# Recurrent-attention-FFN kernel: the residual's maximum is spread over the partitions by an identity product, and the pool engine's squares wait for step four

## The diff under test

The store and the load of the maxima are gone. VectorE multiplies a 128x128 identity by the column of maxima (`spread`), TensorE multiplies this by a matrix of 1/128, so each partition holds all 128 maxima over 128, and VectorE reduces that row from PSUM; the constant `MIX_TOP` takes the factor 128. The product stands in TensorE's order between the third and the fourth tile of the hidden projection; the bound moves in VectorE's order ahead of the fourth hidden tile and of the window's first new state. The identity is made once through memory. The pool engine's four squares of each window wait for the low half of the state of the fourth step. In the last two windows the product stands inside the gate and the condition. Eleven products whose result is not used stand at the start of TensorE's program, and the bound of the mixing weights moves from the setup into the first window.

```diff
-MIX_TOP = 2.0 ** 15 / (4.0 * ROOT_D)
+MIX_TOP = 2.0 ** 15 / (4.0 * ROOT_D * P)
...
-            def spread_peak(n):
-                sp.wait_ge(peak_done, n)
-                sp.dma_start(peak_rows, peak[:, :]).then_inc(peak_out, 16)
-                sp.wait_ge(peak_out, 16 * n)
-                sp.dma_start(peaks[:, :], peak_rows.rearrange("p o -> o p").broadcast_to([P, P])).then_inc(peak_in, 16)
+            def make_identity():
+                square = ident_cells[0:P * P].rearrange("(p q) -> p q", p=P)
+                diagonal = ident_cells.rearrange("(p q) -> p q", q=P + 1)[:, 0:1]
+                sp.wait_ge(ident_zero, 1)
+                sp.dma_start(square, spread[:, :]).then_inc(ident_in, 16)
+                sp.wait_ge(ident_in, 16)
+                sp.dma_start(diagonal, one[:, :], allow_slow_non_contiguous=True).then_inc(ident_in, 16)
+                sp.wait_ge(ident_in, 32)
+                sp.dma_start(ident[:, :], square).then_inc(ident_in, 16)
...
             def attend(s):
...
                 wait(pe, a_taken, s)
+                if s in (0, STEPS // 2):
+                    pe.wait_ge(mix_ready, WINDOWS - 1 if s == 0 else WINDOWS)
...
+            def sum_peak(n):
+
+                pe.wait_ge(peak_spread, n)
+                pe.matmul(ps_peak, share[:, :], spread[:, :], start=True, stop=True).then_inc(peak_sum, 1)
...
                 candidate(g, 0)
-                hidden_proj(g)
+                hidden_proj(g, range(0, 3))
+                if first:
+                    pe.wait_ge(mu_step, 1)
+                    pe.wait_ge(scale_done, 2 * GATE)
+                sum_peak(peak_count(q))
                 if first:
                     top("gate")
+                hidden_proj(g, range(3, KT))
                 ready("cond")
...
+            def idle_products(n):
+                for i in range(n):
+                    pe.matmul(ps[3][:, 0:P], share[:, :], share[:, :], start=True, stop=True)
+
+            pe.wait_ge(consts_done, 4)
+            idle_products(6)
             pe.wait_ge(consts_done, 5)
...
             mm.then_inc(bias_acc, 1)
+            idle_products(5)
             pe.wait_ge(small_in, 48)
             condition("c_z", ps_z)
...
                 keep(g, 3)
+                pool.wait_ge(h_ready, steps(g, 3))
                 for m in range(KT):
                     square(q, m)
...
+            def spread_peak(n):
+
+                dve.wait_ge(peak_done, n)
+                dve.tensor_scalar(spread[:, :], ident[:, :], peak[:, 0:1], None, ALU.mult).then_inc(peak_spread, 1)
...
             def mix_bound(n, count, i):
 
-                dve.wait_ge(peak_in, 16 * count)
-                dve.tensor_reduce(peak_now[:, :], peaks[:, :], AX_X, ALU.max).then_inc(run_step, 1)
+                dve.wait_ge(peak_sum, count)
+                dve.tensor_reduce(peak_now[:, :], ps_peak, AX_X, ALU.max).then_inc(run_step, 1)
...
-                style_peak(q)
                 if first:
                     scale("key")
-                for m in range(KT):
+                    mu_bound()
+                style_peak(q)
+                spread_peak(peak_count(q))
+                for m in range(KT - 1):
                     take_hproj(g, m)
+                if first:
+                    scale("gate")
+                    mix_weights()
+                mix_bound(q, peak_count(q), 0)
+                take_hproj(g, KT - 1)
                 dve.wait_ge(taken["hproj"], tiles(g, KT - 1))
                 new_state(g, 0)
                 if first:
-                    scale("gate")
                     lo_scaled("key")
-                    mix_weights()
-                mix_bound(q, peak_count(q), 0)
                 take_cond(q, 0)
```

More of the change, by code:

```diff
@@ L59, in psum @@
             return ctx.enter_context(nc.psum_tensor(name, shape, F32))
-        peak_rows = nc.dram_tensor("peak_rows", (P, 1), F32, kind="Internal").ap()
+        ident_cells = nc.dram_tensor("ident_cells", (P * (P + 1),), F32, kind="Internal").ap()
         kept_split = {n: nc.dram_tensor("kept_" + n, (P, KT, 2 * D), F32, kind="Internal").ap() for n in STREAMED}
@@ L118, in gru_ffn_kernel @@
         half_peak = sb("half_peak", [P, KT])
-        peaks = sb("peaks", [P, P])
+        ident = sb("ident", [P, P])
+        spread = sb("spread", [P, P])
         peak_now = sb("peak_now", [P, 1])
@@ L137, in gru_ffn_kernel @@
         ps_a = ps_small
+        ps_peak = ps_cols.rearrange("p k b -> p (k b)")[:, P:2 * P]
         small_in = sem("small_in")
@@ L150, in gru_ffn_kernel @@
         stream_in = [sem(f"stream_in{j}") for j in range(KT)]
-        peak_done, peak_out, peak_in = sem("peak_done"), sem("peak_out"), sem("peak_in")
+        peak_done, peak_spread, peak_sum = sem("peak_done"), sem("peak_spread"), sem("peak_sum")
+        ident_zero, ident_in = sem("ident_zero"), sem("ident_in")
         half_done, mu_step, run_step, mix_ready = sem("half_done"), sem("mu_step"), sem("run_step"), sem("mix_ready")
@@ L345, in _ @@
             store_split("w_z")
-            spread_peak(MU_PEAK)
+            make_identity()
             sp.wait_ge(r_moved, 1)
@@ L366, in window @@
                 q = g - 1
-                spread_peak(peak_count(q))
                 if first:
@@ L395, in last_window @@
                     load_att(g, m)
-                spread_peak(peak_count(q))
                 load_value(q)
-                spread_peak(last_peak(0))
                 for j in range(KT):
@@ L405, in final @@
             def final(q):
-                spread_peak(last_peak(1))
                 for j in range(KT):
@@ L495, in attn, with hidden_proj @@
                     by_rows("attn", lambda wp, k, n: wt["attn"][:, wp, k, n * P:(n + 1) * P], hist, m, range(KT))
-            def hidden_proj(g):
-                for m in range(KT):
+            def hidden_proj(g, ms):
+                for m in ms:
                     pe.wait_ge(taken["attn"], tiles(g - 1, m))
@@ L601, in window @@
                 if first:
+                    sum_peak(MU_PEAK)
                     top("key")
                 candidate(g, 0)
-                hidden_proj(g)
+                hidden_proj(g, range(0, 3))
[3 more added lines that the diff above has]
+                sum_peak(peak_count(q))
                 if first:
                     top("gate")
+                hidden_proj(g, range(3, KT))
                 ready("cond")
@@ L674, in last_window @@
                 gate(q, 1, every)
+                sum_peak(last_peak(0))
                 gate(q, 2, every)
@@ L706, in free @@
                         pe.wait_ge(last_taken["key"], parts(0, m))
+                        if m == 2:
+                            sum_peak(last_peak(1))
                 def used(k):
@@ L1432, in mu_peak @@
                 dve.memset(peak_run[:, :], TINY).then_inc(run_step, 1)
+                dve.memset(spread[:, :], 0.0).then_inc(ident_zero, 1)
+            def spread_peak(n):
+                dve.wait_ge(peak_done, n)
+                dve.tensor_scalar(spread[:, :], ident[:, :], peak[:, 0:1], None, ALU.mult).then_inc(peak_spread, 1)
             def mu_bound():
-                dve.wait_ge(peak_in, 16 * MU_PEAK)
-                dve.tensor_reduce(peak_now[:, :], peaks[:, :], AX_X, ALU.max).then_inc(mu_step, 1)
+                dve.wait_ge(peak_sum, MU_PEAK)
+                dve.tensor_reduce(peak_now[:, :], ps_peak, AX_X, ALU.max).then_inc(mu_step, 1)
                 dve.wait_ge(mu_step, 1)
-                dve.tensor_scalar(peak_now[:, :], peak_now[:, :], 2.0, 1.0, ALU.mult, ALU.add).then_inc(mu_step, 1)
+                dve.tensor_scalar(peak_now[:, :], peak_now[:, :], 2.0 * P, 1.0, ALU.mult, ALU.add).then_inc(mu_step, 1)
                 dve.wait_ge(mu_step, 2)
@@ L1591, in window @@
                 if first:
+                    dve.wait_ge(ident_in, 48)
+                    spread_peak(MU_PEAK)
                     largest("key")
@@ L1734, in last_window @@
                 last_peak_of(0)
+                spread_peak(last_peak(0))
+                mix_bound(WINDOWS - 1, last_peak(0), 1)
                 reset(g, 5)
@@ L1738, in last_window @@
                 new_state(g, 5)
-                mix_bound(WINDOWS - 1, last_peak(0), 1)
                 for m in range(KT):
@@ L1849, in final @@
                 last_peak_of(1)
+                spread_peak(last_peak(1))
                 for m in range(KT):
@@ L1974, in _ @@
             lo_weight("cond", range(2, KT))
-            mu_bound()
             dve.wait_ge(cleared, 1)
```

## The program it belongs to

```python
def step(h, xs):
    z = jax.nn.sigmoid(xzt + h @ U_z + vz)
    r = jax.nn.sigmoid(xrt + h @ U_r + vr)
    hh = jnp.tanh(xht + r * h @ U + vh)
    h_new = (1.0 - z) * h + z * hh
    return (h_new, h_new)
...
x = x + cumsum_flat(einsum(h, attn_W) + bias)      # blocks of 512 features
c = einsum('bsi,io->bso', x * ys[:, None, :], weight) * d[:, None, :]
xr = mu_r * c + (1.0 - mu_r) * c_prev
xk = mu_k * c + (1.0 - mu_k) * c_prev
r = sigmoid(xr @ W_r.T)
out = r * (square(relu(xk @ W_k.T)) @ W_v.T)
x = x + out
```

## Baseline

| what | us |
|---|---|
| median of three runs | 2038.04 (2036.7 to 2038.12) |
| the profiled execution's own time | 2035.63 |
| its span in the trace | 2033.8 |
| TensorE busy (share of the span) | 1965.0 (97%) |
| VectorE busy | 1324.1 (65%) |
| ScalarE busy | 595.7 (29%) |
| pool engine (GpSimd) busy | 452.8 (22%) |
| chain that ended last: DMA's share | 9% |

### Its profile

One profiled execution on the slowest core, in us unless ns is written; L12 is line 12 of the kernel. 1 busy time (PEld: TensorE's weight loads), 2 busy tenths in 40 slices (PEclk: granted clock), 3 DMA queues, 4 the chain that ended last, 5 costly groups with the idle time before them and its releaser, 6 DMA issues.

```text
span 2033.8 us, 57862 instructions
## 1 busy us (share of the span) xinstructions
PE 1965.0 (97%) x25252; PEld 1518.9 (75%) x25252; DVE 1324.1 (65%) x2365; ACT 595.7 (29%) x1120; POOL 452.8 (22%) x454
## 2 busy tenths in 40 slices
PE   8998999999999999999999999999999999999997
PEld 8875867767777677776768777687776777767786
DVE  6887567575765757557575675757657576575674
ACT  4334133141321423224141331413214132242333
POOL 0213204032040311304122040320403213031132
PEclk9999999999999999999999999999999999999999
DMA  7211612315133241421415123251331414215121
GB/s 293 107 65 36 215 44 89 111 53 166 44 115 96 59 150 44 150 81 51 137 55 167 54 77 113 65 167 44 104 102 54 161 44 136 87 51 166 45 66 64
DMA packets 70342, 199.75 MB, mean 98 GB/s; under 512 B 10226, under 2 KB 13682, under 8 KB 67955
## 3 DMA queue, kind: packets, MB, share of 16 engines
q1 hardware_dynamic: 70130, 196.40, 30.2%
HBM read 171.19 MB, written 25.18 MB: 97 GB/s over the span
## 4 chain that ended last, share of the span: by engine, by line
PE 54%; DVE 26%; DMA 9%; ACT 5%; issue 4%; DVEq 0%; ACTq 0%; SPq 0%
PE ps L427 13%; PE ps L429 13%; PE ps L428 13%; PE ps_z L434 5%; DMA peak_rows<-peak 5%; PE ps_r L434 5%; PE ps_c L434 5%; DMA peaks<-peak_rows 4%; DVE raw L1504 3%; DVE work L1338 3%; DVE hist L1369 3%; DVE xk_parts L1419 2%; DVE yy L1497 2%; DVE work L1366 2%; ACT raw L874 2%
## 5 line engine op out<-in xcount | busy, mean ns | idle before, releaser
L1258 POOL TENSOR_TENSOR work<-work 128x256 f32<-128x256 f32 x127 | 102.6, 808 | 1314.5 <-ACT work L841 1314.5
L841 ACT ACTIVATE work<-work 128x256 f32<-128x256 f32 x254 | 105.9, 417 | 712.0 <-DVE work L1338 712.0
L434 PEld LDWEIGHTS ps_r<-hist,w_u_r 128*128 128x128 f16 x6096 | 188.8, 98 | 77.0 <-DVE hist L1369 40.7
L434 PE MATMUL ps_r<-hist,w_u_r 128*128 128x64 f16 x6096 | 203.7, 193 | 34.4 <-DVE hist L1369 18.5
L434 PEld LDWEIGHTS ps_c<-rh_parts,w_u_h 128*128 128x128 f16 x6096 | 189.6, 98 | 44.7 <-DVE rh_parts L1347 19.7
L434 PE MATMUL ps_c<-rh_parts,w_u_h 128*128 128x64 f16 x6096 | 199.2, 193 | 12.9 <-DVE rh_parts L1347 12.9
L434 PE MATMUL ps_z<-hist,w_u_z 128*128 128x64 f16 x6096 | 198.6, 193 | 0.0
L427 PE MATMUL ps<-a_parts,stream 128*128 128x512 f32 x480 | 197.1, 411 | 0.0
L427 PE MATMUL ps<-x_parts,stream 128*128 128x512 f32 (+1 forms) x496 | 193.0, 389 | 0.0
L429 PE MATMUL ps<-x_parts,stream 128*128 128x512 f32 (+1 forms) x496 | 189.9, 383 | 0.0
L428 PE MATMUL ps<-x_parts,stream 128*128 128x512 f32 (+1 forms) x496 | 189.6, 382 | 0.0
(11 more groups left out here) (201 smaller groups left out, 3968.3 us busy)
## 6 DMA issues: line engine op xcount, KB each, us to landing
stream<-kept_cond SPq DMA_DIRECT2D x60, 512.0 KB, 4.6
stream<-kept_value SPq DMA_DIRECT2D x60, 512.0 KB, 3.9
stream<-kept_w_r SPq DMA_DIRECT2D x56, 512.0 KB, 4.0
stream<-kept_w_z SPq DMA_DIRECT2D x56, 512.0 KB, 4.6
raw<-x SPq DMA_DIRECT2D x64, 256.0 KB, 3.2
x<-x SPq DMA_DIRECT2D x60, 256.0 KB, 5.7
out<-x SPq DMA_DIRECT2D x60, 256.0 KB, 4.8
kept_w_r<-stream SPq DMA_DIRECT2D x1, 2048.0 KB, 12.2
```

The costliest lines, as they stand in the source:

```text
L434: return pe.matmul(ps_step[:, m], wt[w][:, wp, k, m * P:(m + 1) * P], data[:, dp, k], start=first, stop=last, skip_group_check=True)
L841: act.activation(buf, buf, ACT.Sigmoid).then_inc(done, 1)
L1258: pool.tensor_tensor(kept, zg, state, ALU.mult).then_inc(zh_done, 1)
```

## Forecast, written ahead of the run

TensorE, busy 97% of the span, was taken as the bound, so little more than its idle time could be won: -30 window waits, -6.5 end, -2 idle products, +5 added products make -33 us, or 2005 us, range 1992 to 2022.

## Measured

Faster: a run takes 1.8% less time than it did.

The kernel after takes 2001.34 us (median of four runs, 2000.87 to 2001.98) against 2038.08 us for the kernel before: a ratio of 0.9819, 95% interval 0.9802 to 0.9836, or 36.7 us less. The span in the trace falls from 2033.8 to 1999.1 us, by 34.7 us.

What follows compares the result with a forecast made beforehand.

Steps and rivals of the forecast that it cites:

- VectorE starts about 3 us earlier: In each window, with the bound ahead of the last hidden tile, VectorE starts about 3 us earlier and four waits can close.
- Two thirds of the 45.9 us of waits, 30 us: TensorE's waits for new state halves and reset state, 45.9 us over 15 windows, were to shrink by 30 us.
- New waits appear once these go: Reason for booking only two thirds of the 45.9 us of window waits; the new waits got no size of their own.
- I book nothing extra: Moving the pool squares frees step four but they meet the following reset and delay the value's low parts; no gain counted.
- -6.5 us at the end: Gain booked near the end, where TensorE waits 7.7 us once on the demodulated tile.
- -2 us from the idle products: At the start, the idle products should make the first projection start sooner, a gain of 2 us.
- 0.3 us for each product: Estimated TensorE cost of each of 18 added products of 128 columns, about 5 us together.
- The worst case of the forecast: TensorE stands until VectorE scales the identity, late squares hold the value product; 1.5 us a window net loss, near 2060 us.

## Review

### Why the prediction was right, and where a step of it was off

The forecast was 2005 us with a range of 1992 to 2022; 2001.34 us were measured, against 2038.08 before. Faster had a chance of 0.92: the kernel is faster, clear of the interval. But the gain, 1.8%, is under 2%, as was the forecast's own 1.6%; by a threshold of 2% both would count as the same, to which the prediction gave 0.04.

**The main cause, shown.** The way of the 128 maxima through memory held VectorE's bound, by which the key and gate inputs are scaled. VectorE therefore began the condition tiles of each window late (12.7 us after the maximum in the window read, 10.3 with the product) and reached TensorE late with the reset state and the state of the next steps. With the product instead of the store and the load, TensorE's recorded waits for them fell from 45.9 to 15.7 us and a window from 123.89 to 121.60 us, 29.7 us over the 13 periods that the trace gives. With the product kept and VectorE held up by one 2.28 us reduction at the same place in every window, the window grew to 123.11 us, and 12.1 us of waits for the state's high half came back in those periods. With only the bound put back behind the first new state, it grew by 0.41 us. So it is the delay of VectorE's start that costs, and most of the gain, some 80% (1.87 of 2.28 us a window), came from the removal of the transfers and not from the new order.

Not all of it is priced by a run: the delayed kernel is still 0.77 us a window faster than the kernel before, and no run divides this rest. In the window read, TensorE waits 0.98 us at the fifth step in the kernel before, where the pool engine's squares slow VectorE; in the kernel after and in the delayed one it waits 0.63 us a step later instead. That the missing DMA traffic in itself made the kernel faster can hold for this rest at most, since the traffic was absent in the delayed kernel too.

**"VectorE starts about 3 us earlier".** Right in kind, a little less in size: 2.4 us in the window read.

**"Two thirds of the 45.9 us of waits, 30 us".** The recorded waits, for the new state's high and low halves and for the reset state, fell by 30.2 us, as forecast. The two thirds were not worked out from any row, so that they came out so closely is in part luck. The time gained in the windows is more than the record says: between 262 and 1842 us the waits fell by 26.0 us, from 34.2 to 8.2, the 13 added products cost about 3 us there, and still the 13 windows became 29.7 us shorter. A wait is recorded from the modelled end of the last product. A product of 64 columns is shown with 193 ns, but 48 of them start within about 1.4 us, one every 30 ns, so by estimate each wait hides some 0.16 us in which the next product would have started; 50 waits there became 13, which makes about 6 us. That is the term that was mis-sized. It about covers the 4 us between forecast and result, since the end and the idle products, below, gave about 4 us less than was booked and the added products cost 1 us less.

**"New waits appear once these go".** They did: 8.2 us between 262 and 1842 us for the low half of the state, now at the sixth step of each window instead of the fifth, and 2.7 us once for the scaled identity in the last window.

**"I book nothing extra" for the pool engine's squares, which now wait for the fourth step.** Right. The squares slow VectorE wherever they meet it: the multiply-add that makes the new state (L1370 of the kernel before; the prediction called it a subtraction) takes 1.19 us beside them and 0.35 us in an undisturbed step of the same window, both in the chain of waits. The page "SBUF — State Buffer" of the Trainium skill (section "SBUF: two separate sides") states that VectorE, where it reads two SBUF operands, and GpSimd, where it reads SBUF, lock a shared port pair in turn for a whole instruction; the trace agrees as to the direction, with those two numbers. The wait moves the collision into the next two steps. Chain of the kernel after, one step later (start us, us, what):

```profile
1050.33 1.38 DVE hist L1398
1051.71 1.42 DVE work L1399
1053.22 0.44 DVE hist L1405
1053.71 0.64 PE ps_r L437 x16
```

Now the pool's low-part subtractions (two in 2.87 us from 1049.97) meet the next state, and TensorE waits 0.63 us for its low half. Alone in the kernel before, the wait gained 3 us (ratio 0.9986, 0.9976 to 0.9995). On top of the product it gained nothing: without it a window took 121.44 us instead of 121.60. VectorE, 2.4 us earlier, then has room for the collision: TensorE waits 0.45 us for it in one window, 0.98 us in the kernel before.

**"-6.5 us at the end".** The wait for the last demodulated tile fell from 7.1 to 0.3 us, but 2.7 us for the scaled identity came into the same stretch, and it became 4.5 us shorter.

**"-2 us from the idle products".** Wrong: no such gain was seen. The kernel without them took 2001.0 us beside 2002.07 with them, a difference that the runs do not tell from none; in one trace they delayed the second condition product by 1.2 us, in another they brought it forward by 0.7. The step that failed is that they would make the first projection fast sooner: its products went from one every 0.21 us to one every 0.12 at 19.5 and 17.9 us with them and at 18.8 us without.

**"0.3 us for each product".** A little less: around the product at 1001.52 us the large products, one every 0.23 us, are set back by about 0.23 us, 4 us for 18. VectorE's 0.3 us ahead of the first new state came as booked: the scaling of the identity takes 0.29 us. The worst case of the forecast, TensorE standing for the scaled identity in every window, did not come: VectorE had it ready at 998.2 us and TensorE arrived at 1001.5.

**Open.** Why the kernel before needs 12 to 14 us more on one chip than on the others isn't settled. The only trace from there without the product is that of the kernel before with the pool's wait added. In it the load of the maxima is issued 7.7 us after the store (median of 15 windows) instead of 7.0 and lands in 5.2 us instead of 4.8, VectorE stands 51.2 us for the row of maxima instead of 35.4, and TensorE's wait for the reset state is about twice as long (26.6 against 12.9 us). That is about the size of the difference, but the kernel before itself was not traced there. The kernel with the product but without the pool's wait took 1999.43 us on that chip; the whole change was not run there.

### What to carry to other kernels

A transfer through memory for 128 numbers can be off the critical engine's list of waits and still set its time, through the engine that stands behind it in program order; look at what that engine does next, and follow the chain some twenty microseconds further. When such a delay goes, small waits that it caused at several later places go together, and measures against one of them, like the pool engine's wait here, may be worth nothing afterwards. To price a delay, put one of known length back and read the period.

### What the runs showed of the hardware that was not expected

The 128 maxima took 11.5 us through memory in one window (7.47 us for the store, 4.05 us for the load), and not because other transfers were in the way: between the two issues, 1012.97 and 1020.45 us, the trace shows 144 packets in all and never more than 2 GB/s. The page "DMA: Bandwidth & Descriptors" of the Trainium skill (section "Anatomy of one DMA — SWDGE (gpsimd) path") gives about 2 us as the fixed part of one DMA that the pool engine issues, so by it the two would be an estimated 4 us. These were issued by another queue, SyncE's, and the trace shows almost three times as much.

The start of the program differed between executions: the same ten idle passes took 2.50 and 1.38 us, and the first condition product took 6.7 to 7.1 us in each of three traces, two with idle products ahead of it and one without, where a later one of the same shape took 3.68. The granted clock in the profile does not always tell this: from 15.8 to 17.5 us it was 0.50 (1.2 GHz) in one of these traces and 1.00 (2.4 GHz) in the other two, while products of 256 columns started one every 0.21 us in all three.
